# Attention scores in fp32 on four row groups of the array, with operands moved from SBUF to SBUF

## What was changed

q and k stay fp32. Each head has 8 rows in one of four row groups of 32 partitions (head h in group h % 4), and a score matmul takes these 8 rows alone. The maximum isn't split: TensorE turns it, and it is the ninth row of the query operand, against a row of -1 in the key operand. All operands are moved by DMA from SBUF to SBUF, the rounds through DRAM are gone, and so are the splits on GpSimd. The maximum's matmuls use head h ^ 2, which lies in another row group than head h, and the two kinds alternate. q, k and the layer norm run one step later relative to the heads (s+3 and s+4), and the pipeline has one step less ahead. For plain attention the bias of q and k is added on ScalarE. In the first two steps of each layer the products with the values of the second-to-last burst place come all together (`ONE_BURST`). In the mLSTM, the Exp of a head is issued one head earlier and has four buffers.

```diff
-PIECES = 3
-STACK = PIECES * PIECES * AD
-M_ROWS = PIECES
+ROWS = 32
+SLOTS = P // ROWS
...
-                for t in range(J):
-                    x = nc.tensor.matmul(dst[:, t * T:(t + 1) * T], qs[0:STACK, u4, h, t * P:(t + 1) * P], ks[0:STACK, u4, h, :], start=True, stop=True)
-            x.then_inc(sq_ps, 1)
+                x = nc.tensor.matmul(dst[:, t * T:(t + 1) * T], qs[rows, u4, g, t * P:(t + 1) * P], ks[rows, u4, g, :], start=True, stop=True)
+                if t == J - 1:
+                    x.then_inc(sq_ps, 1)
...
+            rows, g = place_m(h)
...
+            kk = ks[rows, g, c:c + P] if cross else ks[rows, u4, g, c:c + P]
+            x = nc.tensor.matmul(bank[ST + (h * UH + m) % 2][:, t * T:(t + 1) * T], kk, qs[rows, u4, g, :], start=True, stop=True)
...
-                    if live(s + 2):
-                        scores_max(s + 2, (par + 2) % 4, h, m)
-                    if live(s):
-                        scores(s, par, h, m)
+                    for t in range(2):
+                        if live(s + 2) and (t == 0 or not cross):
+                            scores_max(s + 2, (par + 2) % 4, h, m, t)
+                        if live(s):
+                            scores(s, par, h, m, t)
...
-                eng.dma_start(e.bounce_m, e.a_mrow[0:MR, :]).then_inc(mwrote, 16)
-                eng.wait_ge(mwrote, (b + 1) * 16)
-                eng.dma_start(qs[STACK:STACK + M_ROWS, (par + 1) % 4, :, :].rearrange("c h t -> c (h t)"),
-                              e.bounce_m.rearrange("(c g) q -> c (g q)", c=PIECES)).then_inc(mstack, 16)
+                per = MR // SLOTS
+                for i in range(SLOTS):
+                    eng.dma_start(qs[i * ROWS + AD:i * ROWS + AD + 1, (par + 1) % 4, :, :].rearrange("c g t -> c (g t)"),
+                                  e.a_mrow[i * per:(i + 1) * per, :]).then_inc(mstack, 16)
...
+                    for i in range(SLOTS):
+                        eng.dma_start(to[i * ROWS:i * ROWS + AD, q4, :, :].rearrange("d g t -> d (g t)"),
+                                      e.a_qk[i * ROWS:(i + 1) * ROWS, v1, x, :]).then_inc(stacked, 16)
...
-                    after(eng, p_done, k - 1)
-                    nc.scalar.activation(e.m_d[:, h % 2, 0:T], e.m_f[:, u, h, :], ACT.Exp, bias=e.m_acol[:, u, 0, h:h + 1])
+                    after(eng, p_done, k - 3)
+                    nc.scalar.activation(e.m_d[:, x % 4, 0:T], e.m_f[:, w, x, :], ACT.Exp, bias=e.m_acol[:, w, 0, x:x + 1])
```

More of the change, by code:

```diff
@@ L80, in shape_constants @@
     k[:, K_ID:K_ID + P] = np.eye(P, dtype=np.float32)
+    depth = np.zeros(P, int)
     for h in range(AH):
         for d in range(AD):
[L83 removed]
+            o = (h % SLOTS) * ROWS + d * (AH // SLOTS) + h // SLOTS
+            depth[o] = d
             k[h * AD + d, K_PERM + o] = 1.0
@@ L89, in shape_constants @@
     sin = np.repeat(np.sin(freqs).T, 2, axis=0)
-    cos, sin = (np.repeat(a, AH, axis=0).astype(np.float32) for a in (cos, sin))
+    cos, sin = (a[depth].astype(np.float32) for a in (cos, sin))
     k[:, K_COSQ:K_COSQ + T] = cos * np.float32(A_SCALE)
@@ L387, in body @@
                         for f in range(MF):
-                            m = nc.tensor.matmul(bank[T_BANK][:, j * P:(j + 1) * P], token_cols(e.m_hT[:, v1, f, :], j), wT[:, W_MOUT + f, :],
+                            m = nc.tensor.matmul(bank[T_BANK][:, j * P:(j + 1) * P], token_cols(e.m_hT[:, f, :], j), wT[:, W_MOUT + f, :],
                                                  start=(f == 0), stop=(f == MF - 1))
@@ L952 @@
 BESIDE = {
-    "rope": dict(values=((1, 0), (3, 0)), group=3, operand=(3, 9), v=6, mrow=4, turn=(6, 10), oT=13, out=2, xT=14, xn=12, stats=(0, 2, 3)),
-    "plain": dict(values=((1, 0), (3, 0)), group=3, operand=(3, 9), v=6, mrow=4, turn=(6, 10), oT=13, out=2, xT=14, xn=5, stats=(0, 2, 3)),
-    "cross": dict(values=((1, 1), (2, 0), (2, 1), (3, 1)), group=3, operand=(4,), v=NONE, mrow=5, turn=(8, 12), oT=14, out=NONE, xT=12, xn=10, stats=(3, 5, 6)),
+    "rope": dict(values=((1, 0), (3, 0)), group=3, operand=(3, 9), v=6, mrow=3, turn=(6, 10), oT=13, out=1, xT=14, xn=12, stats=(0, 2, 3)),
+    "plain": dict(values=((1, 0), (3, 0)), group=3, operand=(3, 9), v=6, mrow=3, turn=(6, 10), oT=13, out=1, xT=14, xn=5, stats=(0, 2, 3)),
+    "cross": dict(values=((1, 1), (2, 0), (2, 1), (3, 1)), group=3, operand=(4,), v=NONE, mrow=3, turn=(8, 12), oT=14, out=NONE, xT=12, xn=10, stats=(3, 5, 6)),
 }
@@ L1010, in attention @@
         kv_in, kv_T, kv_copy, kv_ps = S("kv_in"), S("kv_T"), S("kv_copy"), S("kv_ps")
-        kv_k, kv_v, kv_part, kv_split, kv_wrote, kv_stacked = S("kv_k"), S("kv_v"), S("kv_part"), S("kv_split"), S("kv_wrote"), S("kv_stacked")
+        kv_k, kv_v, kv_stacked = S("kv_k"), S("kv_v"), S("kv_stacked")
     SQ, ST, PV_BANK, Q_BANK, T_BANK = (0, 1, 6), 2, 4, 5, 7
     NQK = 1 if cross else 2
-    N_STEP = 2 * (PIECES - 1)
-    N_READ = PIECES + (0 if cross else PIECES * PIECES)
-    MR = PIECES * AH * J
+    N_READ = NQK * SLOTS
+    MR = AH * J
     qs, ks = e.a_qs, (e.a_ks_cross if cross else e.a_ks)
+    place = lambda h: (slice((h % SLOTS) * ROWS, (h % SLOTS) * ROWS + AD), h // SLOTS)
+    place_m = lambda h: (slice((h % SLOTS) * ROWS, (h % SLOTS) * ROWS + AD + 1), h // SLOTS)
+    max_col = lambda h: ((h % SLOTS) * (AH // SLOTS) + h // SLOTS) * J
     weights = e.a_p_cross if cross else e.a_p
@@ L1043, in vacated @@
                 return
-    VALUES_AT = {x: t for t, x in enumerate(at["values"])}
+    VALUES_AT = {x: (t,) for t, x in enumerate(at["values"])}
+    ONE_BURST = {at["values"][-2]: tuple(range(KT))}
+    bursts = lambda s: ONE_BURST if isinstance(s, int) and s < base + 2 else VALUES_AT
     LOOPED = (base + 24, base + 24) if cross else (base + 4, base + 24)
[L1048 to L1060, removed]
+    PIPE = (base - 4, base + NB + 1, *LOOPED, 4)
@@ L1062, in pe, with scores_max @@
     def pe(eng):
         before(eng)
-        def scores_max(b, u4, h, m):
+        def scores_max(b, u4, h, m, t):
             k = b * NUN + h * UH + m
-            after(eng, max_done, k + 1 - BACK[h * UH + m])
-            if h == 0 and m == 0:
+            rows, g = place(h ^ 2)
+            if t == 0:
+                after(eng, max_done, k + 1 - BACK[h * UH + m])
+            if t == 0 and h == 0 and m == 0:
                 eng.wait_ge(stacked, (b + 1) * (16 * N_READ))
                 if cross:
-                    eng.wait_ge(kv_stacked, 16 * PIECES * PIECES)
+                    eng.wait_ge(kv_stacked, 16 * SLOTS)
@@ L1072, in scores_max @@
             dst = bank[SQ[TURN[h * UH + m]]]
             if cross:
-                x = nc.tensor.matmul(dst[:, :], qs[0:STACK, u4, h, m * P:(m + 1) * P], ks[0:STACK, h, :], start=True, stop=True)
+                nc.tensor.matmul(dst[:, :], qs[rows, u4, g, m * P:(m + 1) * P], ks[rows, g, :], start=True, stop=True).then_inc(sq_ps, 1)
             else:
-                for t in range(J):
-                    x = nc.tensor.matmul(dst[:, t * T:(t + 1) * T], qs[0:STACK, u4, h, t * P:(t + 1) * P], ks[0:STACK, u4, h, :], start=True, stop=True)
@@ L1078, in scores_max, with scores @@
-            x.then_inc(sq_ps, 1)
-        def scores(b, u4, h, m):
+                x = nc.tensor.matmul(dst[:, t * T:(t + 1) * T], qs[rows, u4, g, t * P:(t + 1) * P], ks[rows, u4, g, :], start=True, stop=True)
+                if t == J - 1:
+                    x.then_inc(sq_ps, 1)
+        def scores(b, u4, h, m, t):
             k = b * NUN + h * UH + m
-            after(eng, exp_done, k - 1)
-            if h == 0 and m == 0:
-                eng.wait_ge(mstack, (b + 1) * 16)
+            rows, g = place_m(h)
+            if t == 0:
+                after(eng, exp_done, k - 1)
+            if t == 0 and h == 0 and m == 0:
+                eng.wait_ge(mstack, (b + 1) * (16 * SLOTS))
@@ L1085, in scores @@
                 if cross:
                     eng.wait_ge(kv_k, 1)
[L1087 to L1092, removed]
+                    eng.wait_ge(kv_v, 2)
@@ L1126, in body @@
                 for m in range(UH):
-                    if live(s + 2):
-                        scores_max(s + 2, (par + 2) % 4, h, m)
-                    if live(s):
-                        scores(s, par, h, m)
[L1131 to L1135, removed]
+                    for t in range(2):
[3 more added lines that the diff above has]
+                            scores(s, par, h, m, t)
+                    for t in bursts(s).get((h % GH, m), ()):
+                        if h < GH and live(s - 1):
+                            values(s - 1, (par + 3) % 4, NGR - 1, t)
+                        if h >= GH and live(s):
+                            values(s, par, h // GH - 1, t)
                 if live(s - 2) and h == at["out"] and not cross:
@@ L1141, in body @@
                 if h == at["mrow"] and live(s + 1):
-                    eng.wait_ge(msplit, s + 2)
+                    eng.wait_ge(max_done, (s + 2) * NUN)
```

(114 more changed lines are left out.)

107 lines of the change are left out of this document (32 added, 75 removed).

## What the kernel has to compute

```python
x = x + mlstm(ln(x)); x = x + experts(ln(x))
x = x + attn_rope(ln(x)); x = x + experts(ln(x))
x = x + attn_plain(ln(x)); x = x + ffn_R(ln(x))
x = x + attn_cross(ln(x)); x = x + ffn_R(ln(x))
# rope and plain, per sequence: q, k, v are [16 heads, 256, 8]
attn = softmax(q @ k.T / sqrt(8)); out = attn @ v
# cross: q = relu(x Wq.T + b), 512 keys and values shared by all sequences
attn = softmax(relu_q @ relu_k.T / sqrt(8)); out = attn @ relu_v + x
```

## The kernel as it stood

| | us |
|---|---|
| median of three executions | 4083.28 |
| the profiled execution: its own time, its span | 4076.96, 4075.2 |
| TensorE busy (matmuls) | 3821.9 (94%) |
| TensorE weight loads | 2557.1 (63%) |
| VectorE busy | 2970.7 (73%) |
| ScalarE busy | 2196.9 (54%) |
| GpSimd busy | 1543.2 (38%) |
| mean granted TensorE clock | 0.931 |

### Profiler output for the unedited kernel

The page is one execution under the profiler, slowest core; times in us unless marked ns, Lnnn a source line. Parts: engine busy times, 40 slices in busy tenths (PEclk is TensorE's granted clock), DMA queues, the critical chain, the costliest instruction groups (busy, mean ns, idle before and its releaser), DMA issues.

```text
span 4075.2 us, 94372 instructions
## 1 busy us (share of the span) xinstructions
PE 3821.9 (94%) x28272; PEld 2557.1 (63%) x28272; DVE 2970.7 (73%) x7803; ACT 2196.9 (54%) x4713; POOL 1543.2 (38%) x2997
## 2 busy tenths in 40 slices
PE   6999999799988999989999799999969999999998
PEld 4777777699975565548989455555823444444438
DVE  3777777688867888857888677886554688888855
ACT  4666666333323666663333266666614577777775
POOL 2434434364444555524444344442521111211106
PEclk9999999799987999999999699999955699999999
DMA  4111111122214444422222344443020011111101
GB/s 127 53 52 41 52 50 43 44 83 83 83 65 92 91 92 93 94 41 84 83 83 83 76 94 92 94 94 65 1 52 18 25 28 32 34 34 28 34 9 42
DMA packets 129907, 251.06 MB, mean 62 GB/s; under 512 B 25332, under 2 KB 105116, under 8 KB 105500
## 3 DMA queue, kind: packets, MB, share of 16 engines
q1 hardware_dynamic: 125380, 245.77, 23.2%
q10 hardware_dynamic: 4288, 2.24, 0.2%
HBM read 208.75 MB, written 39.19 MB: 61 GB/s over the span
## 4 chain that ended last, share of the span: by engine, by line
PE 60%; DMA 11%; DVE 4%; issue 2%; POOL 1%; SPq 1%; ACT 1%; DVEq 0%; POOLq 0%; ACTq 0%
PE bank L641 12%; PE bank L1106 11%; PE bank L1091 9%; DMA bounce_m<-arena 7%; PE bank L1074 7%; PE bank L652 6%; PE bank L1077 3%; PE bank L1151 2%; DMA arena<-bounce_m 2%; PE bank L1170 1%; DVE arena L1271 1%; DMA bounce<-arena 1%; PE bank L228 1%; SPq L1389 1%; PE bank L1139 1%
## 5 line engine op out<-in xcount | busy, mean ns | idle before, releaser
L1201 ACT ACTIVATE arena<-bank 128x512 f32<-128x512 f32 x2048 | 1160.2, 597 | 674.9 <-PE bank L1091 648.8
L1091 PE MATMUL bank<-arena 75*128 75x256 bf16 x4096 | 823.1, 284 | 38.6 <-DMA arena<-bounce_m 33.5
L1273 DVE TENSOR_REDUCE arena<-bank 128x2 f32<-128x512 f32 x1024 | 682.5, 681 | 238.3 <-PE bank L1077 222.6
L1271 DVE TENSOR_REDUCE arena<-bank 128x1 f32<-128x512 f32 x1024 | 670.0, 687 | 227.0 <-PE bank L1074 218.7
L1106 PE MATMUL bank<-arena 128*32 128x256 f32 x8192 | 687.1, 409 | 3.3 <-ACT arena L1209 2.8
L641 PE MATMUL bank<-arena,w 128*128 128x256 f32 x2304 | 567.4, 386 | 5.8 <-POOL arena L812 4.0
L1091 PEld LDWEIGHTS bank<-arena 75*128 75x128 bf16 x4096 | 400.0, 101 | 267.4 <-issue 57.8
L193 POOL TENSOR_TENSOR ln_rstd<-ln_var,neg_half 128x2 f32<-128x2 f32 x256 | 179.5, 701 | 879.2 <-DVE ln_var L188 878.3
L695 ACT ACTIVATE arena<-bank 128x512 f32<-128x512 f32 (+1 forms) x320 | 178.0, 556 | 561.2 <-PE bank L641 531.4
L1074 PE MATMUL bank<-arena 72*128 72x512 bf16 x1024 | 434.3, 427 | 24.1 <-DMA arena<-bounce 21.1
L641 PEld LDWEIGHTS bank<-arena,w 128*128 128x128 f32 x2304 | 416.5, 192 | 61.8 <-issue 8.4
(11 more groups left out here) (159 smaller groups left out, 5841.2 us busy)
## 6 DMA issues: line engine op xcount, KB each, us to landing
arena<-bounce_s SPq DMA_DIRECT2D x64, 1024.0 KB, 4.6
arena<-bounce SPq DMA_DIRECT2D x288, 192.0 KB
arena<-bounce SPq DMA_DIRECT2D x576, 64.0 KB
arena<-bounce_f SPq DMA_DIRECT2D x32, 1024.0 KB, 4.6
bounce<-arena SPq DMA_DIRECT2D x160, 192.0 KB, 2.1
x_res<-L_attn_a_x SPq DMA_DIRECT2D x4, 1024.0 KB, 9.6
out<-x_res SPq DMA_DIRECT2D x32, 128.0 KB, 1.7
bounce_m<-arena SPq DMA_DIRECT2D x96, 24.0 KB, 7.2
```

The lines of the kernel that those rows point to most:

```text
L1091: x = nc.tensor.matmul(bank[ST + (h * UH + m) % 2][:, t * T:(t + 1) * T], kk, qs[0:STACK + M_ROWS, u4, h, :], start=True, stop=True)
L1201: nc.scalar.activation(weights[:, w0:w0 + 2, :].rearrange("p t q -> p (t q)"), bank[ST + (h * UH + m) % 2][:, :], ACT.Exp).then_inc(exp_do ...
L1271: o = nc.vector.tensor_reduce(e.a_max[:, u, h * J + m:h * J + m + 1], src[:, :], X, ALU.max)
L1273: o = nc.vector.tensor_reduce(e.a_max[:, u, h * J:(h + 1) * J], src[:, :].rearrange("p (t k) -> p t k", k=T), X, ALU.max)
```

## On the chip

The edit cost 70.9% of the run time.

The changed kernel takes 6997.29 us (6989.63 to 7001.33), the kernel before on the same chip 4093.64 us: a ratio of 1.709, with an interval of 1.702 to 1.716. The prediction of 4040 us, with a range to 4350, missed by far.

The account below looks back on a forecast made before the run. TensorE was taken to bound all three attentions. From 4083 us, +100 for bursts, -50 for the maximum's waits, -75 for openings and -20 for the mLSTM's Exp gave about 4040 us, range 3860 to 4350.

Parts of the forecast that it names:

- mostly waiting: Opening of each attention: a stretch with TensorE mostly waiting at a clock near 0.57, 70 us and 50 us long.
- Four row groups cost what bf16 did, plus 100 us: Score matmuls: fp32 costs about the same if four row groups stay filled; 0.1 us for each of 1024 bursts, +100 us.
- only the pair within a head overlaps, 4750 us: Attentions: matmuls strictly in order, a head 0.85 us for 0.45, +820 us less savings; slower by over 1%: chance 0.36.
- the waits for the maximum's rows: Score matmuls: a single move takes away most of TensorE's 63 us of waiting through DRAM rounds, -50 us.
- shorter openings of the three attentions: Attention openings: one step less, no splits and no rounds save about 25 us in each of three layers, -75 us.
- the earlier Exp in the mLSTM: mLSTM, where TensorE is already 97% busy: issuing the Exp earlier gives perhaps -20 us.
- GpSimd's freed 547 us: GpSimd's splits: off the path, so removing them saves nothing.

## Looking back

### Why the prediction was wrong

**The main cause is TensorE's clock.** The prediction priced the fp32 score matmuls by their columns at the clock of before: four row groups filled should cost what the bf16 matmuls did. It had no term for the clock, and that is the step that failed. Score matmuls that take 8 or 9 rows of the array leave the three attentions at 1.2 GHz (granted clock 0.54, 0.50, 0.50), where 72 or 75 rows ran at 0.98, 0.93 and, in cross after its slow start, 1.00. Shown from both sides: the changed kernel with its score matmuls widened to 31 and 32 rows, by rows of zeros in the key operand, has clocks of 0.97, 0.98 and 1.00 in the bodies of the three and takes 5040.76 us in place of 6997.29; the kernel before with its bf16 score matmuls cut to 8 and 11 rows has 0.64, 0.50 and 0.50 and takes 5411.13 us in place of 4037.75. So about 1957 of the 2904 us lost are this. (The kernel before took 4093.64 us beside the changed kernel and 4037.75 beside the widened one; as ratios, 1.709 fell to 1.244.)

A busy engine was not the sign to go by: TensorE was busy 99% to 100% at 1.2 GHz in rope, plain and cross. The trace of the kernel before had this already. The prediction took the low clock at the openings for a matter of waiting, "mostly waiting", but TensorE was busy 44.77 of the 70 us of one opening and 27.61 of the 50 us of another, and in cross attention it was 100% busy at 0.50 from 3060 to 3200 us. That stretch also shows that rows are not the whole condition, as its score matmuls took 72 and 75 rows. It follows an opening in which TensorE waited, and the same matmuls ran at the full clock from 3221 us on; what ended it no run shows.

The Trainium skill, "TensorE: Matmul & The Clock Gate", section "Why this matters for your kernels", advises against idle gaps between bursts of matmuls to keep the throughput up. By that rule the changed kernel, with TensorE busy all of the 2200 us from 4500 to 6700 us in cross attention, would have had the full clock there and stayed near the time of its wide form, 5041 us. The trace differs (0.50), and the measurement decides.

**"Four row groups cost what bf16 did, plus 100 us": mis-sized beyond the clock as well.** The prediction added 0.1 us for each of 1024 bursts of values, as a burst empties the array. With 31 and 32 rows, and so nearly with the clock of before, the time is still 1003 us above the kernel before. Measured at 2.4 GHz: two heads together take 1.09 us against 0.90, but a head that stands alone between matmuls that take all rows takes 1.06 against 0.45; in rope three of eight pairs are split so (behind heads 6, 10 and 14). In cross a unit (one of the 32 steps of a sequence, half of a head) takes 1.06 us against 0.54 alone, and two in a row 1.93 against 0.98. So idle row groups cost about half a microsecond for each lone head or unit. By these spacings, as an estimate, rope loses 148 us (it grew by 216) and cross about 510 (it grew by 553). That the units in cross are slow because neighbours in order need the same two row groups is shown in part, by the run that does the first units of two heads and then the second ones: cross attention fell from 1461 to 1342 us.

**The rival, "only the pair within a head overlaps, 4750 us", had the right side and half of the reason.** It put a head or unit at 0.85 us in place of 0.45. In rope and plain, records of two heads start within 0.03 us of each other, so heads do overlap where nothing splits them. In cross, units that share their row groups followed each other at 0.97 to 1.06 us, more than the rival had. The Trainium skill, "TensorE: Matmul & The Clock Gate", section "Part 3: Packing small matmuls", has matmuls start in strict program order. The changed kernel's trace differs: a head that stands alone starts its maximum records one after another, but where two heads follow each other the second head's first records start at 2002.33 us, ahead of the first head's second maximum matmul (2003.32), which stands before them in the program. Better order won little: with fewer pairs split the time fell by 82 us, and with the units of two heads in turn in cross by another 117, to 4842 us. In rope the gain went into waits for VectorE and a lower clock (0.97 to 0.92), in cross into waits for the two score banks.

**The savings.** The prediction counted 50 us for the waits for the maximum's rows, 75 us for shorter openings of the three attentions, and 20 us for the earlier Exp in the mLSTM. The waits, 63 us before, are gone: the list of waits ahead of the score matmuls has no DMA any more, at either clock. The 75 us were not saved. From the last matmul of the layer ahead to the first score matmul it was 65, 60 and 87 us before in rope, plain and cross, and 70, 55 and 104 us after. In rope the first maximum matmul did come earlier (18 us after the experts against 31), but the stretch from it to the first score matmul took 52 us against 34, as the fp32 matmuls for the maximum run at 1.2 GHz there. The mLSTM ended 10 to 11 us earlier in three traces with the earlier Exp and 1 us in the fourth, where 20 were forecast. GpSimd's freed 547 us gave nothing that a trace shows, as forecast.

### What to carry to other kernels

Before matmuls are cut to few rows, price them at both clocks: here the same columns on 8 or 9 rows ran at 1.2 GHz and on 31 or 32 rows, padded with zeros, at 2.4, with no more matmuls. With four row groups filled an fp32 head took 0.55 us and with two 1.06, against 0.45 for stacked bf16 pieces, so count how many small matmuls that don't share a group stand between two that take all rows, and how many banks their readers leave free. A copy or split that is off the critical path, as GpSimd's was, is worth nothing by itself, and here it had bought matmuls of 72 rows.

### What the runs showed that was not expected

- The clock followed the rows of the score matmuls, also in bf16 and without row groups: 0.50 in plain and cross with 8 and 11 rows, against 0.93 and 1.00 with 72 and 75. Rows of zeros in one operand were enough to bring it back. The openings of the three attentions were at a low clock with 72 and 75 rows too (0.57, 0.58, 0.55); there the clock came back, and with 8 to 11 rows it stayed at 0.50 in plain and cross. Only 8 to 11, 31 to 32 and 72 to 75 rows were run; where between them the clock turns is open.
- Many rows didn't secure the clock: the kernel before ran 72 and 75 rows at 0.50 in cross attention for 140 us with TensorE 100% busy, after an opening with waits, and the kernel with 31 and 32 rows and fewer split pairs fell to 0.50 in rope from 1800 to 1806 us, right after TensorE had waited 1.50 us for VectorE.
- A row group's width costs no time by itself: at 2.4 GHz the steps of 31 or 32 rows are 0.21 us apart, at 1.2 GHz those of 8 or 9 rows are 0.42 to 0.43 us apart, and so are those of 31 or 32 rows where the clock was low (1801.22, 1801.65, 1802.07 in the kernel with fewer split pairs). The Trainium skill, "TensorE: Matmul & The Clock Gate", section "Why this matters for your kernels", says that a single matmul of 32 rows takes as long as one of 128; the equal steps of 8 and of 31 rows at 1.2 GHz agree.
- The first step after a matmul that takes all rows is longer: 0.32 us against 0.21 at 2.4 GHz (1609.86, 1610.18, 1610.39).
